# The first mixer of a fused eight-core kernel: sums of products through the identity on TensorE, scans, and a threshold as a maximum of minima

**Profile.** One profiled execution on the slowest core, in us unless ns is written; L12 is line 12 of the kernel. 1 busy time (PEld: TensorE's weight loads), 2 busy tenths in 40 slices (PEclk: granted clock), 3 DMA queues, 4 the chain that ended last, 5 costly groups with the idle time before them and its releaser, 6 DMA issues. The chain is left out here.

```text
span 883.2 us, 14772 instructions; the slowest of 8 cores (873.8 to 883.2 us)
## 1 busy us (share of the span) xinstructions
PE 660.5 (75%) x4920; PEld 445.0 (50%) x4920; DVE 701.2 (79%) x1453; ACT 488.2 (55%) x1082; POOL 489.0 (55%) x520
## 2 busy tenths in 40 slices
PE   2000168998989999899899989998636888696995
PEld 1000025666666666666566657666523444464553
DVE  4989788899999998998998899998658766653444
ACT  0010036686868686868686777777425555363210
POOL 3525696958595958686777868684034405320000
PEclk9555569999999999999999999999967799898787
DMA  6600001010331042105100500001004000000000
GB/s 174 165 0 0 0 0 44 1 43 1 93 75 42 2 104 62 44 1 154 29 27 22 144 23 22 27 17 43 1 16 143 2 1 1 1 2 2 0 1 13
DMA packets 35227, 34.04 MB, mean 39 GB/s; under 512 B 7376, under 2 KB 27600, under 8 KB 35152
## 3 DMA queue, kind: packets, MB, share of 16 engines
q1 hardware_dynamic: 34288, 32.49, 14.0%
q10 hardware_dynamic: 864, 0.61, 0.2%
HBM read 21.82 MB, written 0.26 MB: 25 GB/s over the span
## 5 line engine op out<-in xcount | busy, mean ns | idle before, releaser
L749 POOL TENSOR_TENSOR stack_rn<-stack_ss,all_neg_half 128x8 f32<-128x8 f32 x96 | 170.1, 1779 | 92.4 <-DVE stack_ss L984 91.1
L755 POOL TENSOR_TENSOR stack_t<-stack_qn,stack_sinq 128x256 f32<-128x256 f32 x192 | 157.8, 842 | 22.9 <-DVE stack_qn L989 22.9
L864 PE MATMUL stack_q_ps<-early_wqk,stack_XT 128*128 128x512 f32 x192 | 100.6, 628 | 5.6 <-issue 4.1
L804 ACT COPY early_QT<-stack_tr_ps 64x256 f32<-64x256 f32 x192 | 70.1, 365 | 40.2 <-PE stack_tr_ps L876 38.2
L996 DVE TENSOR_TENSOR stack_t<-stack_qn,stack_cosq 128x512 f32<-128x512 f32 x96 | 83.3, 868 | 0.8
L789 ACT ACTIVATE stack_sq<-stack_q_ps 128x512 f32<-128x512 f32 x96 | 56.9, 600 | 46.0 <-PE stack_q_ps L864 45.4
L982 DVE TENSOR_REDUCE stack_ss<-stack_sq 128x8 f32<-128x512 f32 x96 | 65.1, 678 | 19.7 <-ACT stack_sq L789 19.6
L989 DVE TENSOR_TENSOR stack_qn<-stack_q_ps,stack_rn 128x512 f32<-128x512 f32 x96 | 65.7, 685 | 11.5 <-POOL stack_rn L749 10.0
L876 PE MATMUL stack_tr_ps<-all_first_ident,stack_t 128*128 128x128 f32 x384 | 60.0, 280 | 15.8 <-DVE stack_t L1000 12.7
L876 PEld LDWEIGHTS stack_tr_ps<-all_first_ident,stack_t 128*128 128x128 f32 x384 | 46.5, 144 | 44.5 <-DVE stack_t L1000 30.4
L853 PE MATMUL stack_y_ps<-all_first_ident,all_X 128*128 128x128 f32 x4 | 1.3, 440 | 89.8 <-SPq L723 88.9
(11 more groups left out here) (320 smaller groups left out, 1615.6 us busy)
## 6 DMA issues: line engine op xcount, KB each, us to landing
stack_V<-stack_V SPq DMA_DIRECT2D x24, 384.0 KB, 3.4
early_wqk<-in_wqkv SPq DMA_DIRECT2D x12, 512.0 KB, 6.1
early_wv<-in_wqkv SPq DMA_DIRECT2D x6, 512.0 KB, 9.7
early_wo<-in_wo SPq DMA_DIRECT2D x6, 512.0 KB, 11.3
early_w<-in_w SPq DMA_DIRECT2D x6, 341.0 KB, 10.5
stack_V<-stack_V SPq DMA_DIRECT2D x24, 64.0 KB, 3.1
early_w<-in_w SPq DMA_DIRECT2D x6, 192.0 KB, 8.0
late_moe_w_g<-in_moe_w_g SPq DMA_DIRECT2D x1, 1024.0 KB, 10.2
```

Source lines behind the costliest of these rows:

```text
L749: pool.tensor_tensor(rn[:, n, :], ss[:, n, :], neg_half[:, 0:8], ALU.pow).then_inc(rn_made.sem, 1)
L755: last = pool.tensor_tensor(o, x, s, ALU.mult)
L804: copy(QT[rows, 2 * g:2 * g + 2, 4 * t:4 * t + 4, h, :], tr_ps[rows, 0:2, :].rearrange("p c (w x) -> p c w x", x=W))
L864: mm(bank(step, n)[:], hT(n % 2), wqk[:, p, n // 2].rearrange("p c n -> p (c n)"), start=True, stop=True) \
```

**Timings so far.**

- median of 3 runs: 880.95 us (880.76 to 881.56)
- span of the profiled execution, slowest core (core 4): 883.2 us
- spans of the 8 cores: 873.8 to 883.2 us
- DVE busy: 701.2 us (79%)
- PE busy: 660.5 us (75%)
- POOL busy: 489.0 us (55%)
- ACT busy: 488.2 us (55%)

**Task.**

```
def entmax15(x):                                # over the last axis, 16 long
    x = x / 2.0
    x = x - max(x)
    xs = -sort(-x)
    k = arange(1, 17)
    cum, cumsq = cumsum(xs), cumsum(xs * xs)
    mean = cum / k
    ss = cumsq - cum * mean
    delta = clip((1.0 - ss) / k, 0.0)
    tau = mean - sqrt(delta)
    k_star = sum(tau <= xs) - 1
    return square(clip(x - tau[k_star], 0.0))

x = (y * tril(ones((256, 128)), k=-1)).reshape(c, t, 16, 8)
q, k, v = x @ Wq.T + bq, x @ Wk.T + bk, x @ Wv.T + bv          # 8x8 weights, 16 heads
scores = einsum('cthd,ctgd->cthg', q, k) / sqrt(128)           # heads against heads, per token
out = einsum('cthg,ctgd->cthd', entmax15(scores), v)
```

**Change tried.**

- Every tile's products are now DVE's. They are laid out with the summed index outermost, and PE sums them: each 256 (scores) or 128 (values) wide slice is multiplied by the identity and accumulated in PSUM. Some tiles are folded by halves on DVE first (`SCORE_FOLDS`, `MIX_FOLDS`). The residual is one more such matmul, the bias a matmul of one row.
- POOL keeps a few memsets and the power of the layer norm.
- The sort takes the raw scores; the maximum is its first row. The running sums are two scans along the free axis, which restart at each row by a multiplier of 0.
- The threshold is the maximum over k of min(tau, xs) in place of a count, a comparison and a masked sum.
- `x` comes in two transfers and the tables have a semaphore each. Tiles 1 and 3 need no mask and go first.
- ACT copies the projections and the score sums out of PSUM.

The new lines; those taken out are seen in the kernel above, and the tables' host arrays are reordered to fit:

```diff
-    OWN = {"dve": (0, 1, 2), "pool": (3,)}
-    ORDER = OWN["pool"] + OWN["dve"]
+    EARLY = tuple(j for j in range(CH) if j % HALVES)
+    ORDER = EARLY + tuple(j for j in range(CH) if not j % HALVES)
+    SCORE_FOLDS = {ORDER[0]: 0, ORDER[1]: 0, ORDER[2]: 1, ORDER[3]: 3}
+    MIX_FOLDS = {ORDER[0]: 0, ORDER[1]: 0, ORDER[2]: 1, ORDER[3]: 2}
+    BUFFERS = 3
...
+        own = lambda name, table, source, shape: Tables(m, name, a, {table: (source, shape, F32, False)})
+        weight, masking, biases = own("weight", "w", "mix_w", [QKV]), own("masking", "mask", "mix_mask", [E]), Tables(m, "biases", a, {"bias": ("mix_bias", [QKV], F32, True)})
+        counts = Tables(m, "counts", a, {"inv_count": ("inv_count", [G], F32, True), "neg_count": ("neg_count", [G], F32, True)})
+        w, mask, bias, invk, negk = weight["w"], masking["mask"], biases["bias"], counts["inv_count"], counts["neg_count"]
+        ones = m.sb("ones", [P])
+        runs = m.sb("runs", [R, G])
+        S, U, V = (m.sb(n, [G, R]) for n in ("S", "U", "V"))
+        Z, C1, C2, C3 = (m.sb(n, [R, G]) for n in ("Z", "C1", "C2", "C3"))
+        prod = [m.sb(f"prod{i}", [H * G * D]) for i in range(BUFFERS)]
...
+        xT_ps = m.ps("xT_ps", [CH, P])
+        S_ps = [bank[:, 0:G * H] for bank in qkv_ps]
+        o_ps = [bank[:, 0:E] for bank in qkv_ps]
...
-            sp.dma_start(X[:], a["x"].rearrange("(i p) e -> p i e", p=P)).then_inc(x_landed, 16)
+            view = lambda half: (X[:].rearrange("p (b h) e -> p b h e", h=HALVES)[:, :, half, :],
+                                 a["x"].rearrange("(b h p) e -> p b h e", p=P, h=HALVES)[:, :, half, :])
+            sp.dma_start(*view(1)).then_inc(early_landed, 16)
+            sp.dma_start(*view(0)).then_inc(late_landed, 16)
...
-            k.wait(sp)
+            sp.wait_ge(late_landed, 16)
+            counts.wait(sp)
             fetch_later(sp)
...
-            pool.memset(neg_half[:], -0.5).then_inc(x_landed, 1)
-            k.wait(pool)
-            link = Chain(pool, pool_step, 0)
-            scores(pool, nc.gpsimd, "pool", link)
+            pool.memset(ones[:], 1.0).then_inc(ones_made, 1)
+            pool.memset(neg_half[:], -0.5).then_inc(half_made, 1)
+            pool.memset(runs[:], 1.0).then_inc(runs_made, 1)
+            pool.wait_ge(runs_made, 1)
+            pool.memset(runs[:, :, 0:1], 0.0).then_inc(runs_made, 1)
             zeroed.clear(pool)
...
-            mixed(nc.gpsimd, "pool", link)
-            assert link.n == STEPS["pool"], link.n
+            pool.wait_ge(half_made, 1)
             pool.wait_ge(*var_made(0, 1))
             pool.tensor_tensor(rstd[:], veps[:], neg_half[:, 0:TILES], ALU.pow).then_inc(rstd_made.sem, 1)
...
-            nc.scalar.copy(xT[:], xT_ps[:]).then_inc(xT_kept.sem, 1)
-            act.wait_ge(*sorted_(0, 1))
-            nc.scalar.activation(C2[:], V[:], ACT.Square).then_inc(squared.sem, 1)
+            for table in (weight, biases, masking, counts):
+                table.fetch(act)
+            for n, j in enumerate(ORDER):
+                act.wait_ge(*xT_made(0, n + 1))
+                nc.scalar.copy(xT[:, j, :], xT_ps[:, j, :]).then_inc(xT_kept.sem, 1)
+                act.wait_ge(*qkv_made(0, n + 1))
+                nc.scalar.copy(qkv[:, j, :], qkv_ps[j][:, 0:QKV]).then_inc(qkv_kept.sem, 1)
+            for n, j in enumerate(ORDER):
+                if reduced(j):
+                    act.wait_ge(*S_made(0, n + 1))
+                    nc.scalar.copy(S[:, :, j * H:(j + 1) * H], S_ps[j].rearrange("p (g h) -> p g h", g=G)).then_inc(S_kept.sem, 1)
+            act.wait_ge(*z_made(0, 1))
+            nc.scalar.activation(C2[:], Z[:], ACT.Square).then_inc(squared.sem, 1)
+            act.wait_ge(*summed(0, 1))
+            nc.scalar.activation(C3[:], C1[:], ACT.Square).then_inc(sum_squared.sem, 1)
             act.wait_ge(*delta_made(0, 1))
-            nc.scalar.activation(C1[:], C1[:], ACT.Sqrt).then_inc(root_made.sem, 1)
+            nc.scalar.activation(C3[:], C3[:], ACT.Sqrt).then_inc(root_made.sem, 1)

-            k.wait(pe)
...
+            mm = nc.tensor.matmul
+            biases.wait(pe)
+            pe.wait_ge(ones_made, 1)
             for j in ORDER:
+                mm(qkv_ps[j][:, 0:QKV], ones[0:1, :], bias[0:1, :], start=True, stop=False)
+            first.wait(pe)
+            for n, j in enumerate(ORDER):
+                if j in EARLY:
+                    pe.wait_ge(early_landed, 16)
+                else:
+                    pe.wait_ge(*masked(0, 1))
+                nc.tensor.transpose(xT_ps[:, j, :], X[:, j, :] if j in EARLY else xm[:, j, :], ident[:]).then_inc(xT_made.sem, 1)
+                if n == 0:
+                    weight.wait(pe)
+                pe.wait_ge(*xT_kept(0, n + 1))
+                mm(qkv_ps[j][:, 0:QKV], xT[:, j, :], w[:], start=False, stop=True).then_inc(qkv_made.sem, 1)
+            for n, j in enumerate(ORDER):
+                if reduced(j):
+                    pe.wait_ge(*pairs_made(0, n + 1))
+                    terms = D >> SCORE_FOLDS[j]
+                    for d in range(terms):
+                        last = mm(S_ps[j], ident[:], prod[n % BUFFERS][:, d * G * H:(d + 1) * G * H],
+                                  start=(d == 0), stop=(d == terms - 1))
+                    last.then_inc(S_made.sem, 1)
+            pe.wait_ge(*S_kept(0, sum(reduced(j) for j in ORDER)))
+            for n, j in enumerate(ORDER):
+                mm(o_ps[j], ident[:], X[:, j, :], start=True, stop=False)
+                pe.wait_ge(*pairs_made(0, CH + n + 1))
+                terms = G >> MIX_FOLDS[j]
+                for g in range(terms):
+                    last = mm(o_ps[j], ident[:], prod[(CH + n) % BUFFERS][:, g * E:(g + 1) * E], start=False, stop=(g == terms - 1))
+                last.then_inc(o_made.sem, 1)

...
+            fold, link = Chain(dve, fold_step, 0), Chain(dve, dve_step, 0)
+
+            def product(n, in0, in1, out, folds, total=None):
+                ops = [lambda: tt(out, in0, in1, ALU.mult)]
+                size = H * G * D
+                for k in range(folds):
+                    size //= 2
+                    lo, hi = (prod[n % BUFFERS][:, size * z:size * (z + 1)] for z in range(2))
+                    if total is not None and k == folds - 1:
+                        lo, hi = (half.rearrange("p (g h) -> p g h", g=G) for half in (lo, hi))
+                    ops.append(lambda lo=lo, hi=hi, k=k: tt(lo if total is None or k < folds - 1 else total, lo, hi, ALU.add))
+                for op in ops[:-1]:
+                    fold(op())
+                ops[-1]().then_inc(pairs_made.sem, 1)
+
+            masking.wait(dve)
+            dve.wait_ge(late_landed, 16)
+            both = lambda t: t[:].rearrange("p (b h) e -> p b h e", h=HALVES)[:, :, 0, :]
+            tt(both(xm), both(X), bc(mask[:], 1, CH // HALVES), ALU.mult).then_inc(masked.sem, 1)
+
+            for n, j in enumerate(ORDER):
+                dve.wait_ge(*qkv_kept(0, n + 1))
+                if n >= BUFFERS:
+                    dve.wait_ge(*S_made(0, n - BUFFERS + 1))
+                q = qkv[:, j, 0:E].rearrange("p (d h) -> p d h", d=D)
+                kk = qkv[:, j, E:2 * E].rearrange("p (d g) -> p d g", d=D)
+                product(n, bc(q, 2, G), bc(kk, 3, H), prod[n % BUFFERS][:].rearrange("p (d g h) -> p d g h", d=D, g=G), SCORE_FOLDS[j],
+                        None if reduced(j) else S[:, :, j * H:(j + 1) * H])
+
+            dve.wait_ge(*S_kept(0, sum(reduced(j) for j in ORDER)))
+            dve.wait_ge(*pairs_made(0, CH))
+            order = Chain(dve, sort_step, 0)
             src, dst = S, U
             for size in (2, 4, 8, 16):
                 j = size // 2
@@ -297,43 +316,61 @@
...
+                        order.free(tt(v(dst, up), v(src, 0), v(src, 1), ALU.max))
+                        order.free(tt(v(dst, 1 - up), v(src, 0), v(src, 1), ALU.min))
+                    order.settle()
                     src, dst = dst, (V if dst is U else U)
                     j //= 2
...
+            assert src is V and order.n == SORT, order.n
+
+            flat = lambda t: t[:].rearrange("p a b -> p (a b)")
+            sums = U[:].rearrange("p a b -> p (a b)").rearrange("p (r g) -> p r g", g=G)
+            link(ts(top[:], V[:, 0, :], SCALE, None, ALU.mult))
+            fused(Z[:].rearrange("p r g -> p g r"), V[:], SCALE, bc(top[:], 1, G), ALU.mult, ALU.subtract).then_inc(z_made.sem, 1)
+            dve.wait_ge(runs_made, 2)
+            counts.wait(dve)
+            dve.wait_ge(*z_made(0, 1))
+            nc.vector.tensor_tensor_scan(flat(C1), flat(runs), flat(Z), 0.0, ALU.mult, ALU.add).then_inc(summed.sem, 1)
+            dve.wait_ge(*squared(0, 1))
+            link(nc.vector.tensor_tensor_scan(flat(U), flat(runs), flat(C2), 0.0, ALU.mult, ALU.add))
+            link(fused(sums, sums, -1.0, bc(negk[:], 1, R), ALU.add, ALU.mult))
+            dve.wait_ge(*sum_squared(0, 1))
```

(143 more changed lines are left out.)

**Forecast.** The prediction took the mixer, one chain on DVE that the stack waits for, as the bound; savings of 4.5 us up to the sort, 6 to the values and 10 in the values part made 20.5 us, giving 860.5 us, range 852 to 870.

**Effect.** New time over old: 0.9776, so faster.

The changed kernel takes 861.86 us (median of 4 runs) against 881.0 us: the ratio is 0.9776 (95% interval 0.976 to 0.9792), which is 19.7 us less. The range was 852 to 870 and the likeliest case 860.5. The slowest core of the profiled execution spans 859.8 us.

The account below looks back on a forecast made before the run.

Parts of the forecast that it names:

- A mixer that ends earlier is a kernel that ends earlier, one for one: Mixer to kernel end: the stack starts only when X is written, so the 20.5 us saved carries through whole.
- every core loses the same: All cores: what the mixer's chain on DVE loses, every core loses, with the rest of the kernel untouched.
- Up to the sort: Mixer's start to the sort (36.6 us): DVE sheds work, PE becomes the limit, sort starts at 32 us, 4.5 earlier.
- Sort to weights: Sort's end to the values (24.8 us): serial adds and half the threshold's operations go, two scans come; 19 us, 6 less.
- The values part: Values to X written (29.3 us): products fall from 5.9 to 2.29 us each without busy POOL; about 19 us, 10 less.
- The way to the other side: PE's sums: early rate stays, each 128-column term costs 0.91 us, 48 take 44 us; time 892 us; chance of slower 0.04.

**Why the prediction was right, and which of its steps were not.**

**The main cause.** The mixer is one chain of dependent work, the stack starts when it ends, and the change takes 19.8 us out of it (its output X is done at 105.0 and 85.2 us, mean of the 8 cores); the kernel got 19.7 us faster (ratio 0.9776; medians 881.0 and 861.86 us). Two parts carry nearly all. First, the sums of the value products on PE: with DVE making them instead, everything else as changed, the kernel took 871.67 us and X was done 9.3 us later. Second, the new threshold: put into a kernel that still summed on DVE, it made X 9.5 us earlier, 5.8 of them between sort and weights, where fifteen serial adds (5.1 us) and strided reductions (1.87 us each) gave way to two scans (2.29 us each); the others ahead of the sort, where the maximum and the shift are gone. PE's sums pay because a DVE reduction of 2,048 costs as much time as the product that it follows or more (2.29 us, 3.58 with a stride), while PE works beside DVE's next product. Along the runs the account closes: threshold 9.5, PE's value sums 9.4, the new order of the value products 1.3, an earlier sort 1.0, less 1.4 for POOL's tile moved to DVE, makes 19.8 us.

**A mixer that ends earlier is a kernel that ends earlier, one for one.** Held, 19.8 against 19.7 us. But "every core loses the same" did not: the bias table lands between 6.1 and 8.7 us, depending on the core, and PE waits for it first, so the last operation on X starts between 83.0 and 86.5 us, where it started between 103.7 and 105.1.

**Up to the sort, 4.5 us less, with PE as the limit.** This term came out a little too large: 3.6 us in the mean, 1.8 between the two slowest cores. The price of the parts was right (four one-row matmuls 5.4 us, 256 columns 0.54 us each), but the wait for the bias table and for ACT's copies between projections, 0.45 to 0.52 us each, was not in the sum. That PE is the limit, the run without bias matmuls shows: with DVE adding the bias (and ACT's copy of the projections gone with it), the sort starts 10.0 us earlier and the kernel takes 850.33 us. Moving them did not help: with each bias matmul behind its projection the time was 861.14 us.

**Sort to weights, 6 us less, as the serial adds and half the threshold's operations go.** Held: 5.8 us. The two scans take 2.29 us each on 1,024 elements, 1.9 times an elementwise operation of that size. The Trainium skill says of the built-in `tensor_tensor_scan` that it "runs at half throughput" ("DVE: opcode table, instruction layouts, handler registers and perf-mode slots", section "Datapath and trigger behaviour"); the trace agrees.

**The values part, 10 us less because the products are free of POOL.** The size held, 10.4 us, and the reason was the step that failed. I priced a value product alone by a score product alone, 2.29 us, though the two read in different orders; the first value product of the kernel before, which started just ahead of POOL's, already took 3.92 us. With all products on DVE and POOL without any, the value products still took 3.91 us, the kernel 887.75 us against 886.83 on that chip: freeing DVE of its neighbour gained just what POOL's tile cost. The price of 2.2 us per product came true by luck, through the new order of the operands, which the forecast did not reckon with. Alone that order would have been worth little: with sums on DVE it gives the gain back in a strided reduction (3.58 us against 2.29), 1.3 us net in four tiles. What made most of the 10 us is that the sums left DVE, 9.4 us; the forecast's sum left the reductions out too, but did not name them as the gain. The two belong together: the new order pays only where no reduction on DVE has to read what it wrote.

**The way to the other side, PE slow throughout and a 128-column term as dear as one of 256.** It did not come: 16 terms took 6.29 us at the start and 3.74 later, 0.39 and 0.23 us a term. The slow start is real and small: with PE kept busy through the sort the first 16 terms took 3.84 us and the part 2.0 us less, but the stack's first projections took about 1 us more, and the time, 862.28 us, does not show a gain (on that chip one kernel ran from 880.6 to 889.4 us).

**Left open.** The score sums on PE were not undone alone, so their share is known only together with the new order and the start: a kernel with old sums and new threshold reaches the sort at 34.3 us, the changed one at 33.3. Sums on PE with the old order of the value products were not run either, so how the 10 us divide between order and PE is known only along one path.

**What to carry to other kernels.**

A sum over a middle index is a candidate for accumulation through the identity on an idle TensorE when the engine that makes the products is the chain; what it saves is the whole reduction, here 2.3 to 3.6 us for each 2,048 products. Before blaming a neighbour for a slow operation, look for the same operation in the same order of access without the neighbour. And what is put on the idle engine "for free" still stands in that engine's own chain: without the four one-row matmuls, and with the bias added by DVE, the mixer ended 30 us earlier than before the change in place of 20.

**What the runs showed of the hardware.**

- **Stride on DVE.** On fp32 in SBUF, a product of 2,048 with both inputs strided in the inner loop took 3.91 us against 2.29; a reduction of 2,048 with a stride of 512 bytes 3.58 against 2.29; an operation on 1,024 that writes with a stride 1.88 against 1.23. The Trainium skill's "SBUF — State Buffer", section "Door 1: The DMA port swizzle", speaks of lines of 16 bytes and a penalty for each access that crosses into a new one; the traces agree in direction.
- **DVE beside POOL.** A product with two inputs in SBUF took 8.88 us in place of 3.91 beside POOL's product, while reductions kept their 2.29 us; a `tensor_scalar` on 16 elements took 6.66 us beside two memsets on one core, and 3.21 us on the other seven. The Trainium skill's "SBUF — State Buffer", section "Who interferes with whom", has both engines take turns on a shared pair of ports for whole instructions, and `tensor_reduce` never among them; these rows agree.
- **The granted clock near the start.** The stretches of the changed kernel, core 5 (A:B, length, busy us and count of PE, PEld, DVE, ACT, POOL, then the granted clock, DMA share, GB/s):

```profile
11.00:13.00 2.00, 2.00 (x4) 1.06 (x4) 0.00 (x0) 0.00 (x0) 0.00 (x0) 1.00 0.55 106
...
72.00:75.00 3.00, 3.00 (x16) 3.00 (x15) 2.96 (x3) 0.00 (x0) 0.00 (x0) 0.50 0.02 5
75.00:78.00 3.00, 3.00 (x27) 3.00 (x26) 2.28 (x2) 0.00 (x0) 0.00 (x0) 0.93 0.00 0
78.00:81.00 3.00, 3.00 (x29) 3.00 (x28) 2.93 (x5) 0.00 (x0) 0.00 (x0) 1.00 0.00 0
```

  From 72 us on the record and the pace go together: 16 instructions in 3 us at 0.50 (1.2 GHz), 29 at 1.00 (2.4 GHz). Early on they do not: the record says 1.00 at 11 to 13 us and throughout the score sums, yet on this core PE ran 4 of their instructions (256 columns) in each us from 24 to 27 and 6 or 7 in each us from 28 to 33. So ahead of the record's first change the durations tell the pace and this record does not. After the 5.4 us of one-row matmuls all projections were still slow, on all 8 cores (no instruction under 844 ns); without the one-row matmuls three cores had one of 486 ns, and in the kernel before, whose four projections run back to back, five cores had. Whether it is the single row or the pauses between projections that keeps PE slow was not tried apart.
